# Moving the additions of expert outputs from GpSimd to VectorE, and a reciprocal root of three operations a round

## The edit

All additions of expert outputs are on VectorE; GpSimd has none, and the signal `added` is gone. In the first mixture batches 0 and 1 are added and normalised one after the other, then batches 2 and 3 are added in steps k = 0 and 1 of the self-attention, whose norm parts move one step later. In the last mixture VectorE adds batches 0 and 1, normalises four tiles, adds batches 2 and 3, normalises four tiles; the first store waits for the first signal instead of the second. A round of the reciprocal root has three operations instead of four. The counts of `Steps` go from 17 to 14.

```diff
             sp.wait_ge(*FFN1("x_ready", 1))
             sp.dma_start(rows_out[:, 0:early], x_res[:, 0:early]).then_inc(stored, 16)
             sp.wait_ge(*FFN1("x_ready", 2))
@@ norm_part
                 elif part < 6:
-                    step(V.tensor_tensor(r, y, y, ALU.mult))
+                    step(V.scalar_tensor_tensor(r, y, -0.5, y, ALU.mult, ALU.mult))
                     step(V.tensor_tensor(r, r, v, ALU.mult))
-                    step(V.tensor_scalar(r, r, -0.5, 1.5, ALU.mult, ALU.add))
-                    step(V.tensor_tensor(y, y, r, ALU.mult))
+                    step(V.scalar_tensor_tensor(y, r, 1.5, y, ALU.add, ALU.mult))
@@ VectorE
-            def add_outputs(S, moe, step):
-                dve.wait_ge(*S("fetched", 16, 0))
+            def add_outputs(S, moe, step, b):
+                dve.wait_ge(*S("fetched", 16, b))
+                y = y_acc[:, 2 * b:2 * b + 2, :]
                 for k in range(moe.picks):
-                    step(V.tensor_tensor(y_acc[:, 0:2], y_acc[:, 0:2], picks_of(moe, 0)[:, k], ALU.add))
+                    step(V.tensor_tensor(y, y, picks_of(moe, b)[:, k], ALU.add))
@@ after the first mixture
-            add_outputs(S, MOE0, step)
-            normalise((0, 1), step, S["x_ready"])
-            norm_of(S, MOE0, (2, 3), step)
+            for b in range(2):
+                add_outputs(S, MOE0, step, b)
+                normalise((2 * b, 2 * b + 1), step, S["x_ready"])
             self1_in()
@@ step k of the self-attention
-                if k == 0:
-                    dve.wait_ge(*FFN0("added", 3 * MOE0.picks))
+                if k < 2:
+                    add_outputs(FFN0, MOE0, step, k + 2)
                 if b == 0:
-                    for part in ((0, 1), (2, 3), (4, 5), (6,))[j]:
+                    for part in ((), (0, 1), (2, 3, 4), (5, 6))[j]:
                         norm_part(part, (4, 5, 6, 7), step, FFN0["x_ready"])
@@ after the last mixture
-            add_outputs(S, MOE1, step)
-            normalise((0, 1), step, S["x_ready"])
-            norm_of(S, MOE1, (2, 3), step)
-            norm_of(S, MOE1, (4, 5, 6, 7), step)
+            for half in range(2):
+                add_outputs(S, MOE1, step, 2 * half)
+                add_outputs(S, MOE1, step, 2 * half + 1)
+                normalise(tuple(range(4 * half, 4 * half + 4)), step, S["x_ready"])
@@ GpSimd
-            def add_outputs(S, moe, inits):
-                pool.wait_ge(*S("y_init", inits))
-                done = 0
-                for b in range(1, BATCH):
-                    y = y_acc[:, 2 * b:2 * b + 2, :]
-                    pool.wait_ge(*S("fetched", 16, b))
-                    for k in range(moe.picks):
-                        P.tensor_tensor(y, y, picks_of(moe, b)[:, k], ALU.add).then_inc(S["added"], 1)
-                        done += 1
-                        pool.wait_ge(*S("added", done))
```

More of the change, by code:

```diff
@@ L312, in decoder_kernel @@
         per_tile = ("t_psum", "t_ready", "gu_psum", "act_ready", "h_ready", "hT_psum", "hT_ready", "y_psum", "y_copied")
-        moe_sems = {n: sem(f"ffn_{n}") for n in per_batch + shared_batch + shared + single + per_tile + ("x_copied", "row_ready", "added")}
+        moe_sems = {n: sem(f"ffn_{n}") for n in per_batch + shared_batch + shared + single + per_tile + ("x_copied", "row_ready")}
         moe_sems["sent"] = [sem(f"ffn_sent{i}") for i in range(4)]
@@ L320, in decoder_kernel @@
                            **{n: 1 for n in single}, "x_ready": 3, **{n: MOE0.tiles for n in per_tile},
-                           "x_copied": 2, "added": 3 * MOE0.picks, "row_ready": 1 + 2 * MOE0.picks,
+                           "x_copied": 2,  "row_ready": 1 + 2 * MOE0.picks,
                            "sent": 16 * TILES, "loaded": 16 * MOE0.tiles // 4,
@@ L476, in _ @@
             rows_out, early = out.rearrange("(i p) d -> p i d", p=128), TILES - 4
+            sp.wait_ge(*FFN1("x_ready", 1))
+            sp.dma_start(rows_out[:, 0:early], x_res[:, 0:early]).then_inc(stored, 16)
             sp.wait_ge(*FFN1("x_ready", 2))
-            sp.dma_start(rows_out[:, 0:early], x_res[:, 0:early]).then_inc(stored, 16)
-            sp.wait_ge(*FFN1("x_ready", 3))
             sp.dma_start(rows_out[:, early:TILES], x_res[:, early:TILES]).then_inc(stored, 16)
@@ L1560, in late_norm @@
                 dve.wait_ge(*S("y_ready", BATCH))
-                normalise(LATE, Steps(dve, steps["ln"], stage, 17), S["x_ready"])
+                normalise(LATE, Steps(dve, steps["ln"], stage, 14), S["x_ready"])
             def add_rows(S, b):
@@ L1688, in heads @@
                 step = Steps(dve, steps["cross0_heads"], b, 2 * GROUPS)
-                early = Steps(dve, steps["early_ln"], 0, 17)
+                early = Steps(dve, steps["early_ln"], 0, 14)
                 for i in range(GROUPS + 4):
@@ L1828, in expert_tiles @@
                     turn(moe.tiles + u, u, second=u == 0, third=u <= 1)
-            def add_outputs(S, moe, step):
-                dve.wait_ge(*S("fetched", 16, 0))
+            def add_outputs(S, moe, step, b):
+                dve.wait_ge(*S("fetched", 16, b))
+                y = y_acc[:, 2 * b:2 * b + 2, :]
                 for k in range(moe.picks):
-                    step(V.tensor_tensor(y_acc[:, 0:2], y_acc[:, 0:2], picks_of(moe, 0)[:, k], ALU.add))
-            def norm_of(S, moe, tiles, step):
-                dve.wait_ge(*S("added", moe.picks * (tiles[-1] // 2)))
-                normalise(tiles, step, S["x_ready"])
+                    step(V.tensor_tensor(y, y, picks_of(moe, b)[:, k], ALU.add))
             def collect_logits(S, moe):
@@ L2000, in full_heads @@
             def full_heads(S, b, step, quantised, more):
-                early = Steps(dve, steps["early_ln"], 1, 17)
+                early = Steps(dve, steps["early_ln"], 1, 14)
                 for h in range(HEADS + 5):
@@ L2209, in send_outputs @@
                                          in_=y_tile[j % 4], in_offset=None).then_inc(S["stored"][j % 4], 16)
-            def add_outputs(S, moe, inits):
-                pool.wait_ge(*S("y_init", inits))
-                done = 0
-                for b in range(1, BATCH):
-                    y = y_acc[:, 2 * b:2 * b + 2, :]
-                    pool.wait_ge(*S("fetched", 16, b))
-                    for k in range(moe.picks):
-                        P.tensor_tensor(y, y, picks_of(moe, b)[:, k], ALU.add).then_inc(S["added"], 1)
-                        done += 1
-                        pool.wait_ge(*S("added", done))
             send_rows(FFN0, MOE0)
             send_outputs(FFN0, MOE0)
-            add_outputs(FFN0, MOE0, BATCH)
             S = CROSS1
@@ L2230, in _ @@
             send_outputs(FFN1, MOE1)
-            add_outputs(FFN1, MOE1, 1)
 _TRANSPOSED = ("L0_xattn_Wq", "L0_xattn_Wk", "L0_xattn_Wv", "L0_xattn_Wo")
```

## The program it belongs to

```python
x = _layernorm(x + _L0_attn_ref(x, ...))     # causal self-attention
x = _layernorm(x + _L0_xattn_ref(x, ctx, ...))
x = _layernorm(x + _L0_ffn_ref(x, ...))      # 64 experts, 4 picks a token, and a shared part
x = _layernorm(x + _L1_attn_ref(x, ...))
x = _layernorm(x + _L1_xattn_ref(x, ctx, ...))
x = _layernorm(x + _L1_ffn_ref(x, ...))      # 8 experts, 2 picks a token

def _layernorm(x, axis=-1, eps=1e-05):
    m = jnp.mean(x, axis=axis, keepdims=True)
    v = jnp.var(x, axis=axis, keepdims=True)
    return (x - m) / jnp.sqrt(v + eps)
```

## Where the time went without the edit

| | us |
|---|---|
| median of 3 runs | 1091.81 |
| lowest, highest | 1087.30, 1095.37 |
| the profiled execution's own time | 1090.62 |
| its span in the trace | 1088.6 |
| TensorE busy in it | 793.0 (73%) |
| VectorE busy | 590.3 (54%) |
| ScalarE busy | 467.7 (43%) |
| GpSimd busy | 220.0 (20%) |

### Its profile

How to read it: one execution, slowest core, us unless ns; L and a number is a source line. 1 busy time by engine, 2 the same in 40 slices (tenths; PEclk the granted TensorE clock), 3 DMA queues, 4 the chain that set the end, 5 groups by cost and what they waited for, 6 DMA issues and landing times.

```text
span 1088.6 us, 17282 instructions
## 1 busy us (share of the span) xinstructions
PE 793.0 (73%) x4739; PEld 544.5 (50%) x4741; DVE 590.3 (54%) x2112; ACT 467.7 (43%) x1246; POOL 220.0 (20%) x232
## 2 busy tenths in 40 slices
PE   5897677767667888870788874779776634999970
PEld 3665445446555767760555643444443322666640
DVE  4557433545614665656667868667569430323327
ACT  1888443334113444430488770767576421111100
POOL 1210011000473666565000000000000033111122
PEclk9999799767797999995799996695898756999995
DMA  9950190000125555546000001900000002111003
GB/s 299 325 177 2 39 423 2 0 1 1 49 103 166 164 169 165 165 136 221 1 1 2 2 1 60 405 1 0 0 0 1 1 31 85 40 48 46 32 32 112
DMA packets 57860, 95.40 MB, mean 88 GB/s; under 512 B 6993, under 2 KB 49361, under 8 KB 56273
## 3 DMA queue, kind: packets, MB, share of 16 engines
q1 hardware_dynamic: 49200, 71.65, 20.1%
q0 software_dynamic: 8064, 22.08, 5.7%
q10 hardware_dynamic: 544, 1.05, 0.3%
HBM read 55.78 MB, written 38.97 MB: 87 GB/s over the span
## 4 chain that ended last, share of the span: by engine, by line
PE 54%; DVE 16%; ACT 12%; issue 10%; POOL 4%; DMA 3%; SPq 0%; DVEq 0%; ACTq 0%
PE psum L795 12%; PE psum L811 9%; PE psum L508 5%; POOL sorted_x L2199 4%; ACT expert_in L1393 3%; PE psum L1006 3%; PE psum L921 3%; PE psum L785 3%; PE psum L500 3%; PE psum L802 2%; PE psum L933 2%; PE psum L577 2%; PE psum L897 1%; PE psum L492 1%; PE psum L522 1%
## 5 line engine op out<-in xcount | busy, mean ns | idle before, releaser
L2207 POOL DMA_INDIRECT y_rows<-work x120 | 114.9, 958 | 197.7 <-DVE work L1818 182.4
L795 PE MATMUL psum<-expert_in,work 128*128 x576 | 148.8, 389 | 1.1 <-issue 1.1
L1794 DVE CAST work<-work 128x1 f32 (+1 forms) x120 | 18.5, 154 | 188.3 <-ACT work L1298 187.1
L811 PE MATMUL psum<-expert_out,work 128*128 x384 | 108.2, 395 | 1.2 <-DVE work L1818 0.7
L795 PEld LDWEIGHTS psum<-expert_in,work 128*128 128x128 f32 x576 | 87.1, 195 | 37.2 <-issue 36.5
L1290 ACT ACTIVATE work<-work 128x2 f32<-128x2 f32 x120 | 24.4, 203 | 165.3 <-PE psum L785 157.1
L785 PE MATMUL psum<-const,work 128*128 128x128 f32 x240 | 49.0, 287 | 54.4 <-DMA work<-sorted_x 38.2
L2142 POOL TENSOR_TENSOR work<-work,w_region 128x512 f32<-128x512 f32 x8 | 10.1, 1263 | 344.7 <-DVE y_acc L1567 205.4
L1468 ACT ACTIVATE work<-psum,work 128x256 f32<-128x256 f32 x128 | 70.9, 561 | 8.2 <-DVE work L2012 7.6
L811 PEld LDWEIGHTS psum<-expert_out,work 128*128 128x128 f32 x384 | 63.7, 191 | 13.1 <-issue 6.4
L785 PEld LDWEIGHTS psum<-const,work 128*128 128x128 f32 x240 | 32.5, 145 | 74.4 <-DMA work<-sorted_x 39.7
(11 more groups left out here) (247 smaller groups left out, 1628.9 us busy)
## 6 DMA issues: line engine op xcount, KB each, us to landing
expert_in<-in_expert_in SPq DMA_DIRECT2D x8, 2048.0 KB, 14.7
sorted_x<-expert_out SPq DMA_DIRECT2D x15, 1032.0 KB, 13.6
work<-sorted_x SPq DMA_DIRECT2D x120, 129.0 KB
expert_out<-in_expert_out SPq DMA_DIRECT2D x4, 2048.0 KB, 28.0
work<-y_rows SPq DMA_DIRECT2D x4, 1024.0 KB, 9.6
work<-y_rows SPq DMA_DIRECT2D x4, 512.0 KB, 5.4
y_rows<-work POOLq DMA_INDIRECT x120, 2.4
out<-x_res SPq DMA_DIRECT2D x2, 512.0 KB, 2.9
```

The lines of the kernel that those rows point to most:

```text
L795: last = mm(dst, xgT[a][:, kc, :], w, start=kc == 0, stop=kc == 1)
L811: last = mm(bank[moe.y_banks[a]][:, 0:DIM], hidT[a][:, n * 128:(n + 1) * 128], w_d[:, bass.ds(e_d, 1), n, :], start=n == 0, stop=n == n_k - 1)
L2207: P.indirect_dma_start(out=y_rows[moe.stage], out_offset=bass.IndirectOffsetOnAxis(ap=y_to[:, j:j + 1], axis=0), in_=y_tile[j % 4], in_off ...
```

## Forecast, written ahead of the run

VectorE was taken to bound the kernel where the change acts. 8.5 - 1.0 + 5.1 + 2.4 = 15.0 us, so 1091.8 becomes about 1077 us, 1.4% faster; range 1070 to 1084.

## Measured

The kernel now needs 1.0% less time.

| | before | after |
|---|---|---|
| median, us | 1090.01 (5 runs) | 1082.40 (5 runs) |
| lowest, highest | 1087.30, 1095.37 | 1071.76, 1083.74 |
| ratio after / before | | 0.990, 95% interval 0.9869 to 0.9930 |
| the profiled execution | 1090.62 | 1083.74 |
| its span in the trace | 1088.6 | 1081.9 |

The kernel is 1.0% faster (0.7 to 1.3%), at the 1% bound that the chances were given for; 1.4% was forecast.

What follows compares the result with a forecast made beforehand.

Steps and rivals of the forecast that it cites:

- the 1% bound that the chances were given for: Whole kernel: chance 0.85 of faster by over 1%, 0.13 of within 1%, 0.02 of slower.
- The long root operations come from GpSimd: Behind the first mixture: root operations of 161 ns take up to 1,103 ns because VectorE waits for GpSimd's additions.
- Batch 0 ready 9.6 us sooner, batch 1 8.2 us: Behind the first mixture: batch 0 ready at 505.3 us, batch 1 at 512.4 instead of about 520.6.
- 8.5 us for the attention that needs both: Self-attention behind the first mixture: it needs batches 0 and 1, gain taken as 8.5 us.
- 1.0 us given back by eight additions within the attention: First two self-attention steps: eight additions of 0.72 us, 5.8 us, move in; loss counted as 1 us.
- 5.1 us at the end: First addition to last store at the kernel's end: 16.9 us instead of 22.0, 5.1 us less.
- The undisturbed norm of four tiles with its store: Norm behind a mixture: four tiles take 6.2 us from first statistics to issued store.
- 2.4 us from the shorter root at the ends of the four attentions: Ends of the four attentions: shorter root saves 0.6 us each, if the scalar-tensor form costs the same 0.16 us.
- All else unchanged: Rest of the kernel: no term in the sum; TensorE's clock was named only as a reason for the range.

## Review

### Why the prediction was right in direction and too large in size

**The main cause of the outcome.** GpSimd's additions in SBUF no longer run beside VectorE's chain of tiny dependent operations. Two stretches became 13.5 us shorter by that and by the shorter root: 176.2 to 167.7 us from the first addition behind the first mixture to the last residual sum of the self-attention, and 22.0 to 17.0 us at the end. With GpSimd adding again, into a buffer that nobody reads, 7.7 and 4.4 us of it were lost again; VectorE's own additions, slowed beside GpSimd's, are 2.8 and 2.1 us of the loss. With the additions moved and the old root kept, 7.1 and 3.7 us were gained; with the root shortened and the additions left on GpSimd, 0.3 and 1.8. The whole kernel gained 7.6 us (1090.0 to 1082.4) where 15.0 were forecast: in the profiled execution the cross-attention behind that self-attention, in which the change does no more than shorten the root, took 5.9 us longer at a lower clock of TensorE.

That the median lies inside the stated range of 1070 to 1084 us owes something to luck as well: five runs of the kernel had a median of 1082.4, four later ones 1074.9, for a reason that the sum did not hold.

**The long root operations come from GpSimd: right.** It was forecast from operations of 161 ns that took up to 1,103 ns while GpSimd added. In the kernel after the longest takes 167 ns; with GpSimd adding for nobody every second one beside it takes 1.11 us again. What is seen fits a lock held for a whole GpSimd instruction: a long and a short operation together last 1.34 us, one GpSimd addition with the gap behind it. The Trainium skill, "SBUF — State Buffer", section "Who interferes with whom", says that the two engines share a pair of ports as an exclusive lock, and that a VectorE instruction of at most one SBUF input outside the two-port modes does not contend. The trace agrees: the statistics beside GpSimd took 0.75 us as without it, while the operations that waited have two inputs or are of the tensor-scalar form. Of that form are the last operation of the root's seed, 1.11 us instead of 0.17, and the output of the norm, 2.6 us instead of 0.7 for two tiles; the same section of the Trainium skill counts tensor-scalar among the forms that can enter a two-port mode. That only every second operation waited is what the traces show; that the others fall into the gap between two GpSimd instructions is a reading of it and was not tested.

**Batch 0 ready 9.6 us sooner, batch 1 8.2 us: right; 8.5 us for the attention that needs both: 7.6.** From the first addition TensorE's first rows took 7.23 us instead of 16.69, 9.5 less, and VectorE's preparations for the attention began after 14.2 us instead of 22.4, 8.2 less. The first values of the attention were ready 7.6 us sooner (28.2 to 20.6 us), not 8.5: TensorE ran two of its three projections at 1.2 GHz (3.78 us) where one had been (the other two 2.00 us).

**1.0 us given back by eight additions within the attention: right in kind, too high.** VectorE waited there in any case; from the second step's maxima to the third's it took 8.75 us instead of 8.50. The whole stretch gained 8.5 us in the first pair of traces and 8.2 on the average of two traces each, where 7.5 was forecast. Put ahead of the attention, the same eight additions cost 6.6 us.

**5.1 us at the end: right.** Measured 5.0 (22.00 to 17.03 us). The undisturbed norm of four tiles with its store was put at 6.2 us; its rows give 6.27 (1078.99 to 1085.26), and with that the sum gives 5.0 too.

**2.4 us from the shorter root at the ends of the four attentions: this term failed.** The operation itself is as cheap as assumed (161 ns), and the last cross-attention's end shows the 0.6 us: VectorE begins to write the normalised rows 4.2 us after the start of the residual sum instead of 4.8. But the stretch from that sum through the second mixture took 201.6 us in both traces of the kernel after and 201.3 and 201.4 in those of the kernel before. TensorE's clock, at 1.2 GHz through most of the routing and into the first expert tile, returned to 2.4 GHz 54.2 us after that sum in both traces before and 55.2 and 55.5 us after it in those of after, and TensorE was busy 155.2 and 155.4 us there instead of 153.9: more of its work ran slow. The root does not settle this alone: with the additions moved and the old root kept the clock returned 57.2 us after the sum and the stretch took 202.8 us. From the third sum of the first cross-attention to the first addition it took 286.7 and 286.1 us in the two traces of after, 288.7 and 289.5 before, but 289.8 with the root alone, so that gain can't be put down to the root. All four traces of kernels with both changes lie at 286.1 to 286.7, all four with one of them or none at 288.7 to 289.8; none of the moved additions runs in that stretch, and why it is shorter is open. So the 0.6 us was there at the operation, and no stretch behind it kept it for sure.

**All else unchanged: this is the step that failed most.** The sum let the cross-attention stay at its 187.6 us. It took 193.4 us in the profiled execution, at a granted clock of 0.69 instead of 0.77, and 176.9 us at 0.81 in another trace of the same kernel, whose runs reach from 1064.5 to 1086.6 us. The range named the clock as a reason for its width; the sum did not have it. The Trainium skill, "TensorE: Matmul & The Clock Gate", section "What's actually happening", says that how many matmuls run slow at a kernel's start varies from run to run, and puts the cost of that warm-up below 1% of a typical kernel. The two traces of one kernel here agree that it varies, but far from the start, and by more: 16.6 us in one stretch, 1.5% of the kernel. What in the changed kernels lets the clock fall that far to either side, while 43 runs of the kernel before never had a mean clock over 0.858, is not settled.

### What to carry to other kernels

Do not put GpSimd work on SBUF beside a chain of tiny dependent VectorE operations: every second one can wait for a GpSimd instruction to end. Here such an operation took 1.11 us instead of 0.16, and a norm of two tiles 13.6 us instead of 4.8. Put work that has no deadline into the idle time of a later stage of the same engine, where four additions of 0.72 us made a step 0.25 us longer, and not ahead of it, where eight cost 6.6 us. And when a kernel's clock swings between runs, judge a change by the stretches it touches, in two traces of each kernel: those behind the first mixture repeated within 0.3 us, while whole runs of one kernel differed by 22 us.

### What the runs showed of the hardware that was not expected

One program, the same instructions: the cross-attention took 176.9 us at a mean granted clock of 0.81 and 193.4 us at 0.69, while the stretches behind the first mixture around it repeated within 0.3 us. TensorE was busy 138.4 and 156.7 us in it.

With VectorE and GpSimd both adding tiles of 128 x 512 in alternation, VectorE's additions took 1.64 us instead of 0.69, and GpSimd's beside them 1.6 to 1.8 us instead of 1.26.

With the root alone shortened, TensorE started 2.7 us sooner behind the first mixture (24.6 us idle instead of 27.1), ran three projections at 1.2 GHz instead of one, and had its values ready 1.0 us later after the first addition than before (29.2 against 28.2 us).
